# Attention on TensorE: the order of denominators and numerators around the second half of scores

### What is the reference?

```python
def polynomial_attention(q, k, v, degree, is_causal):
    a = jnp.einsum('bhnd,bhmd->bhnm', q, k) ** degree      # degree = 4
    if is_causal:
        a = jnp.tril(a)
    denom = jnp.sum(a, axis=-1, keepdims=True)
    return jnp.einsum('bhnm,bhmd->bhnd', a / denom, v)
...
x = x + ga * _L0_attn_ref(h, L0_attn_w_qkv, L0_attn_w_out, L0_attn_ln_scale, L0_attn_ln_bias)
h = _layernorm(x, axis=-1) * (1 + cb) + sb
x = x + gb * _L0_ffn_ref(h, L0_ffn_w_gate, L0_ffn_w_up, L0_ffn_w_down)
```

### Which lines change?

In each step the denominators stand between the two halves of scores, and the numerators behind the second half. Each of the two now waits for the powers. The wait for the free PSUM pair at a chunk's start moves to the denominators. The numerators always signal that a step's powers are used, where before the denominators did so in steps that had them.

```diff
             def numerators(g, st):
 
                 j, i = steps[st]
                 n0 = first_query(st)
-                if i == 0:
-
-                    wait(pe, squares_ready, g * U + (swap_at(j - 1) if j > 0 else swap_at(NCH - 1) - U) - SCOREBUF + 1)
                 if i == BPC * j:
                     pe.wait_ge(v_loaded[j], (g + 1) * 16)
                 wait_powers(pe, g, st)
...
-                if st in by_dma:
-                    mm.then_inc(step_used, 1)
+                mm.then_inc(step_used, 1)
 
             def denominators(g, st):
...
                 if st in by_dma:
                     return
+                if i == 0:
+
+                    wait(pe, squares_ready, g * U + (swap_at(j - 1) if j > 0 else swap_at(NCH - 1) - U) - SCOREBUF + 1)
+                wait_powers(pe, g, st)
...
-                mm.then_inc(step_used, 1)
 
             def group(g):
...
                     scores(g, HALVES * s)
                     if begun:
-                        numerators(of, turn - WEIGH_LAG)
+                        denominators(of, turn - WEIGH_LAG)
                     scores(g, HALVES * s + 1)
                     if begun:
-                        denominators(of, turn - WEIGH_LAG)
+                        numerators(of, turn - WEIGH_LAG)
...
             for turn in range(S, S + WEIGH_LAG):
+                denominators(NG - 1, turn - WEIGH_LAG)
                 numerators(NG - 1, turn - WEIGH_LAG)
-                denominators(NG - 1, turn - WEIGH_LAG)
```

### Where does the old version spend its time?

How to read it: one execution, slowest core, us unless ns; L and a number is a source line. 1 busy time by engine, 2 the same in 40 slices (tenths; PEclk the granted TensorE clock), 3 DMA queues, 4 the chain that set the end, 5 groups by cost and what they waited for, 6 DMA issues and landing times. The chain is left out here.

```text
span 2806.7 us, 59140 instructions
## 1 busy us (share of the span) xinstructions
PE 2751.9 (98%) x24144; PEld 1312.9 (47%) x24144; DVE 2077.5 (74%) x2202; ACT 1693.1 (60%) x2207; POOL 498.3 (18%) x418
## 2 busy tenths in 40 slices
PE   8999999999999999999999979999999999999999
PEld 6888733333333333333333334455555555555554
DVE  5777789998999989999999966655555555555555
ACT  5777688999998989898999944322222222222222
POOL 4888701211122101121112101000000000000000
PEclk9999999999999999999999999999999999999999
DMA  5444558878678867778568643110101010101000
GB/s 176 126 113 116 136 133 178 199 158 191 152 169 183 174 148 170 176 167 186 140 143 184 123 111 117 46 46 1 45 1 46 1 45 1 46 0 46 1 16 16
DMA packets 218291, 296.57 MB, mean 106 GB/s; under 512 B 96304, under 2 KB 145456, under 8 KB 216496
## 3 DMA queue, kind: packets, MB, share of 16 engines
q0 software_dynamic: 40896, 148.92, 25.1%
q1 hardware_dynamic: 177136, 143.99, 18.4%
HBM read 111.97 MB, written 42.20 MB: 55 GB/s over the span
## 5 line engine op out<-in xcount | busy, mean ns | idle before, releaser
L1078 ACT ACTIVATE squares<-pair_ps 128x1024 f32<-128x1024 f32 (+3 forms) x1152 | 1037.8, 965 | 83.0 <-PE pair_ps L959 76.6
L1281 DVE TENSOR_TENSOR powers<-squares 128x2048 f32<-128x2048 f32 x404 | 906.4, 2286 | 73.2 <-ACT squares L1078 71.3
L959 PE MATMUL pair_ps<-first_q,shared 128*32 128x512 f16 (+3 forms) x9216 | 636.7, 363 | 11.5 <-ACT squares L1078 5.1
L979 PE MATMUL pair_ps<-powers,shared 128*32 128x512 f32 (+3 forms) x4608 | 554.4, 558 | 0.8 <-ACT squares L1078 0.7
L959 PEld LDWEIGHTS pair_ps<-first_q,shared 128*32 128x32 f16 x9216 | 238.2, 97 | 616.1 <-issue 439.9
L998 PE MATMUL pair_ps<-powers,ones 128*32 128x512 f32 (+3 forms) x3552 | 417.0, 546 | 0.0
L1625 ACT ACTIVATE shared<-ring,unscale 128x512 f32<-128x512 f32 x128 | 87.9, 687 | 513.9 <-PE ring L1531 513.9
L1545 PE MATMUL y_ps<-w_down,kept 128*128 128x512 f16 x1488 | 328.3, 381 | 0.0
L1702 DVE SCALAR_TENSOR_TENSOR hid<-ring,unscale,shared 128x512 f32<-128x512 f32 x128 | 96.0, 750 | 289.3 <-ACT shared L1625 285.2
L1135 POOL DMA_DIRECT2D power_sum<-powers x216 | 186.5, 916 | 677.2 <-DVE powers L1281 383.8
L1545 PEld LDWEIGHTS y_ps<-w_down,kept 128*128 128x128 f16 x1488 | 146.2, 98 | 177.7 <-issue 6.7
(11 more groups left out here) (193 smaller groups left out, 3205.8 us busy)
## 6 DMA issues: line engine op xcount, KB each, us to landing
power_sum<-powers POOLq DMA_DIRECT2D x264, 512.0 KB, 5.8
shared<-qk_scr SPq DMA_DIRECT2D x128, 128.0 KB, 4.9
first_q<-qk_scr SPq DMA_DIRECT2D x128, 128.0 KB, 3.6
x_in<-in_x SPq DMA_DIRECT2D x32, 256.0 KB, 2.9
v_scr<-v_out SPq DMA_DIRECT2D x32, 256.0 KB, 2.5
qk_scr<-qk_round SPq DMA_DIRECT2D x32, 256.0 KB, 2.4
qk_scr<-qk_rest SPq DMA_DIRECT2D x32, 256.0 KB, 2.5
shared<-v_scr SPq DMA_DIRECT2D x32, 256.0 KB, 5.3
```

The lines of the kernel that those rows point to most:

```text
L959: mm = pe.matmul(score_pair[g, u][r * D:(r + 1) * D, h, n0:], k_stack[i // BPC][:, hh, m0:m0 + D], q_stack[j % QBUF][:, hh, n0:], start=Tr ...
L979: mm = pe.matmul(sums_pair[g, j][hh * D:(hh + 1) * D, 0, n0:], v_grp[:, i, hh * D:(hh + 1) * D], both(powers, st, POWBUF)[:, hh, n0:], sta ...
L1078: act.activation(half(squares, u, SQBUF)[:, :, n0:], score_pair[g, u][:, :, n0:], ACT.Square).then_inc(squares_ready, 1)
L1281: dve.tensor_tensor(pw[:, :, :], sq[:, :, :], sq[:, :, :], ALU.mult).then_inc(dve_powers, 1)
```

### How fast was the old version?

| | |
|---|---|
| median of 3 runs | 2808.05 us (2806.68 to 2811.29) |
| the profiled execution | 2808.44 us, span 2806.7 us |
| TensorE matmuls busy | 2751.9 us, 98% |
| VectorE busy | 2077.5 us, 74% |
| ScalarE busy | 1693.1 us, 60% |
| scores, L959 | x9216, 636.7 us busy |
| numerators, L979 | x4608, 554.4 us busy |
| denominators, L998 | x3552, 417.0 us busy |

### What happened to the run time?

The edit hardly moved the run time (+0.35%).

The changed kernel took 2817.75 us (median of 8 runs, 2815.80 to 2825.72), the kernel before 2809.11 us (8 runs, 2805.58 to 2811.29). The ratio is 1.0035, with a 95% interval of 1.0025 to 1.0045: slower, by about 9.8 us (the two medians lie 8.6 us apart). The 8 runs of the kernel before include the 3 named ahead of the change. The profiled execution of the changed kernel was its longest, 2825.72 us with a span of 2824.0 us.

The account below looks back on a forecast made before the run. The prediction took TensorE to bound attention. Removed 0 and added 0, with 0 to 2 us estimated for two tighter waits, gave 2808.05 + about 0.5, forecast as 2808.5 us, range 2804 to 2815 us.

Parts of the forecast that it names:

- Removed: 0. Added: 0.: Attention: two pieces of about 0.86 us each swap places on TensorE's path, no matmul comes or goes, 0 us change.
- The wait for the DMA sum: Chunk ends in attention: wait moves ahead of 0.43 and about 0.22 us of work; 0 to 2 us with closer halves.
- closer halves of scores: Attention steps without denominators: second half's squares due 0.26 us tighter; 0 to 2 us together with the DMA sum's wait.
- The rival in the prediction: Attention: ScalarE can't serve closer pairs, about 0.26 us lost in half of 132 steps, 17 us, 2825 us; slower: chance 0.09.

### Why was the prediction wrong: the program grew by 152 instructions?

**The main cause is not the order of the work.** It is where the change put the loop of a later phase in TensorE's program. That program comes by DMA in blocks of 256 instructions (188 packets of 16 KB). The 152 added wait instructions moved the loop of the MLP, a phase that the change doesn't touch, from place 65 to place 217, counted modulo 256 from the compiled program's start. After each of the two taken branches TensorE then ran out of instructions and stood still for 2.6 us, and the MLP took 1135.0 us and not 1127.7 us. In the old order, 156 added waits that put the loop at place 221 cost 0.21 to 0.29% (6 to 8 us), whether they stood ahead of the denominators or of the scores, and eight more of the latter removed it all (place 229, ratio 0.9999). With 104 more instructions the changed kernel itself fell from a ratio of 1.0035 to 1.0014, that is by some 6 of its 10 us. The remaining 4 us also show with the new order alone.

**What the MLP's 7.3 us are made of.** By the starts of the same matmuls in the two profiles, the changed kernel fell behind by 2.4 us at the first taken branch and by 4.4 us at the second, behind which the granted clock fell. That is 6.8 us in all. Ahead of the loop it fell behind by another 2.2 us, where TensorE waited longer for VectorE's `hid` (7.2 and 2.4 us, against 6.1 and 1.4 us), and elsewhere it gained 1.6 us. The two kernels with the old order and the loop at place 221 fell behind by 7.4 and 7.6 us at the two branches, and by 3.9 and 4.0 us ahead of the loop, with the same longer waits for `hid`. Their MLP is 10 us longer in the single profile, while their median is 6 to 8 us longer. What delays `hid` there was not tested.

**How the stall comes about, as far as the traces show it.** TensorE's sequencer takes the branch 3.8 us before the engine has worked off what was queued (branch at 2115.34 us, the loop's first matmul at 2119.11 us). In the trace of the changed kernel, the fetches of queue 8, the one that carries the instructions, start and end thus behind that branch, in us from the branch:

```
first block     1.1 to 2.1
second block    4.1 to 5.3
TensorE goes on at 6.9
third block     8.0 to 9.3
```

The first block hides behind the queued work. With six instructions left in it (the block ends behind place 222), the second, which is asked for 3 us after the first, does not. Before, the fetches came just as late (1.1 to 2.4 and 4.5 to 5.8), but 158 instructions were left in the first block, which last 17 us at one weight load and one matmul in 0.216 us. The Trainium skill, "Runtime: NRT & Kernel Launch", section "Instruction fetch mechanics", says that instructions come in 16 KiB blocks of 256, fetched in sequence, and that a taken branch whose target is not held forces a fetch; the packets of 16 KB and the stalls of 2.6 to 3.1 us at places 217 and 221 agree, and at the other places such a fetch cost at most 0.2 us. That the place in the block decides what the branch costs is what the ten kernels show.

**"Removed: 0. Added: 0."** This is the step that failed. The prediction took the time to be unchanged because no matmul came or went, and it counted matmuls only. It was right for those, and the steady rhythm is the same to 0.01 us (0.43 us for a half of scores, 0.86 us for four numerators). But the diff plainly adds a second wait for the powers in every step that has denominators, and these are instructions in a stream that is itself a transfer: 152 more of them, of which the later loop paid 2.6 us at each taken branch. In attention they cost nothing that can be told: with the old order it took 1287.5 us in the profile without them, 1287.3 us with 156 ahead of the denominators, and 1286.9 and 1287.4 us with 164 and 181 ahead of the scores. With 156 ahead of the scores one profile had 1291.3 us, 2.7 us of them waits for the DMA sum.

**The wait for the DMA sum.** This term was sized too small. At a chunk's end TensorE waits until the powers that the DMA adds up have landed, and the new order asks for them 0.65 us earlier. The prediction gave 0 to 2 us for this wait and for the closer halves of scores together, as one wait of 0.38 us was on record and most chunk ends seemed to have slack. With the added waits left out, or made harmless by place, the new order took 0.14 to 0.16% more (intervals 0.05 to 0.26%), some 4 us. The prediction put 0.5 us into its sum for both. The profiles of these kernels show 2.6 to 3.2 us of waiting for the sum, 5.5 us in that of the changed kernel, against 0.4 us before. But this is no full account: with only the chunk ends in the new order the profile had 2.8 us of such waits and the time was 2809.2 us against 2808.3 us, and with all but the chunk ends in the new order it was 2809.2 us too. And four profiles of kernels with the old order had 0.4, 0.8, 1.1 and 2.7 us of them, so they differ by more than the 0.65 us by which the wait moved. How the some 4 us divide between the chunk ends and the other steps, and which wait makes them, stays open.

**The closer halves of scores.** In the 132 steps that have no denominators the second half of scores now follows the first directly. The rival in the prediction was that ScalarE could not serve this closer pair in half of these steps, 17 us in all. That did not happen: TensorE's idle time for squares at its scores was 3.0 us after and 4.5 us before, and with the new order in all those steps, but not at the chunk ends, the kernel's ratio was 1.0003.

**The size of the profiled run.** It was 2825.72 us where the median was 2817.75 us. One stall of 2.49 us put down to issue stands in attention, at 459 us, with half the clock for 3.4 us behind it, and no other trace of this case has it there. TensorE went on 1.5 us after a packet of queue 8 had landed (456.5 to 457.6 us), as behind the branches. It is left out of the account.

### What carries over to other kernels?

A reordering is costed by its instructions as well as by its work: a repeated wait cost nothing that could be told where it stood, but it moved the loop behind it in TensorE's program. Where a phase that wasn't touched gets slower, look for idle time put down to issue just behind a loop's branch and compare the loop's place in its 256-instruction block; wait once where the second consumer follows the first on the same engine. A loss of a few tenths of a per cent after such a diff should be tested with harmless instructions added before it is put down to the order.

### What was not expected of the hardware?

- A taken branch of this loop cost TensorE at most 0.2 us or 2.6 to 3.1 us, by the place of its target: at most 0.2 us at places 61, 65, 229 and 246, and 2.6 to 3.1 us at 217 and 221.
- The blocks do not start where the compiled program does: both stalls began behind place 222 of 256, as if 33 instructions stood ahead of the program. A loop at place 229, behind that end, did not stall.
- After a branch the second block was asked for 3.0 to 3.9 us after the first, in every trace, and where TensorE stalled it went on 1.4 to 1.6 us after that block had landed.
- Behind one of its two stalls, of 2.58 us each, the granted clock of the changed kernel fell to 1.2 GHz for 3.4 us (0.53 as a mean over three of them), and behind the other it did not. The kernel fell behind by 4.4 us at the one and by 2.4 us at the other, so that a stall can cost more than its own length.
